# GpSimd waits for its transfers at every second tile while the last layer's rows are dispatched

### What is the reference?

```python
def moe(x, Wg, W1, W2, W3):                      # in the mixing branch
    probs = jax.nn.softmax(flat @ Wg, axis=-1)
    topp, topi = jax.lax.top_k(probs, TOPK)      # TOPK = 2, E = 8
    ...
    for e in range(E):
        h = jax.nn.silu(flat @ W1[e]) * (flat @ W3[e])
        out = out + cw[:, e:e + 1] * (h @ W2[e])

def _moe(t, gate_w, gate_b, mlp1_w, mlp1_b, mlp2_w, mlp2_b):   # in the gating branch
    top_v, top_i = jax.lax.top_k(t @ gate_w + gate_b, K)       # K = 2
    ...
        h = _swiglu(t @ w1 + b1)
        y = h @ w2 + b2
        return (acc + we[:, None] * y, None)
```

### What does the change do?

GpSimd waits, after the return of every odd tile from 3 to 17, until all sends and returns that it has begun have landed. For this the returns are counted in groups of two tiles, where there were groups of four, over the same seven semaphores; so GpSimd also waits, ahead of every even tile from 14, for the returns of the group that used the semaphore last, and VectorE waits for a buffer's return in groups of two.

```diff
     def returned(self, g):
 
         every = len(self.row_out)
-        return self.row_out[g % every].at(sum(min(4, self.TILES - 4 * k) for k in range(g % every, g + 1, every)) - 1)
+        return self.row_out[g % every].at(2 * (g // every) + 1)
 
     def done(self, t):
 
-        groups = -(-t // 4)
+        groups = -(-t // 2)
         return [self.returned(g) for g in range(groups - len(self.row_out), groups)]
...
             m = t - 4
             if m >= 0:
-                if m % 4 == 0 and m >= self.RETURNS:
-                    v.wait_ge(*self.returned((m - self.RETURNS) // 4))
+                if m % 2 == 0 and m >= self.RETURNS:
+                    v.wait_ge(*self.returned((m - self.RETURNS) // 2))
                 v.wait_ge(*self.prod2.at(m))
...
         for t in range(self.TILES):
             if t >= self.SEND:
                 take(send, 2)
+            if t % 2 == 0 and t >= 2 * len(self.row_out):
+                g.wait_ge(*self.returned(t // 2 - len(self.row_out)))
             ys = n.ys[3] if self.ffn(t) else n.ys[2]
             g.wait_ge(*self.to.at(t))
             g.wait_ge(*self.y.at(t))
             g.indirect_dma_start(ys[:, :], bass.IndirectOffsetOnAxis(ap=n.back_to[:, t:t + 1], axis=0), self.yb[t % self.RETURNS], None,
-                                 bounds_check=ys.shape[0] - 1, oob_is_err=False).then_inc(*self.row_out[t // 4 % len(self.row_out)].up())
+                                 bounds_check=ys.shape[0] - 1, oob_is_err=False).then_inc(*self.row_out[t // 2 % len(self.row_out)].up())
+            if t % 2 and self.SEND <= t < self.SEND + NT:
+                g.wait_ge(*self.sent.sent.at(2 * (t - self.SEND) + 1))
+                g.wait_ge(*self.returned(t // 2))
             yield
```

### What does the profiler show before the change?

One profiled execution on the slowest core, in us unless ns is written; L12 is line 12 of the kernel. 1 busy time (PEld: TensorE's weight loads), 2 busy tenths in 40 slices (PEclk: granted clock), 3 DMA queues, 4 the chain that ended last, 5 costly groups with the idle time before them and its releaser, 6 DMA issues. The chain is left out here.

```text
span 898.3 us, 14398 instructions
## 1 busy us (share of the span) xinstructions
PE 675.3 (75%) x4255; PEld 506.7 (56%) x4255; DVE 587.5 (65%) x1621; ACT 396.3 (44%) x951; POOL 287.2 (32%) x300
## 2 busy tenths in 40 slices
PE   4889957762588739705996779899997669979890
PEld 3889834752566628605885657556664435546560
DVE  5566558646779822177666655789993688953884
ACT  3200324553554313304453433577776535546562
POOL 2253125360000056500100000245542047777661
PEclk9999969785699959956998578999998879989995
DMA  9993001221100042035500832122221013222514
GB/s 288 225 229 167 1 10 48 53 56 47 47 1 1 0 34 26 24 94 214 226 0 11 196 91 79 27 74 81 80 59 26 12 43 83 79 73 73 171 57 140
DMA packets 79561, 72.90 MB, mean 81 GB/s; under 512 B 9617, under 2 KB 73884, under 8 KB 78976
## 3 DMA queue, kind: packets, MB, share of 16 engines
q1 hardware_dynamic: 70112, 58.57, 24.7%
q0 software_dynamic: 7072, 12.38, 5.5%
q10 hardware_dynamic: 2304, 1.05, 0.4%
HBM read 42.83 MB, written 27.42 MB: 78 GB/s over the span
## 5 line engine op out<-in xcount | busy, mean ns | idle before, releaser
L3390 POOL DMA_INDIRECT ys<-work,back_to x78 | 79.9, 1025 | 66.9 <-DVE work L3362 37.3
L2490 DVE TENSOR_REDUCE work<-banks 128x2 f32<-128x512 f32 x128 | 82.7, 682 | 10.5 <-PE banks L2481 9.9
L3296 PE MATMUL banks<-weights,work 128*128 x156 | 84.9, 628 | 0.0
L2481 PE MATMUL banks<-work 96*128 96x256 bf16 x256 | 48.6, 274 | 8.5 <-DVE work L2490 5.0
L1183 POOL DMA_INDIRECT g<-rows,back_to x16 | 15.3, 957 | 122.9 <-DVE back_to L1901 118.3
L3277 PEld LDWEIGHTS banks<-consts,work 128*128 128x128 f32 x156 | 19.1, 144 | 62.7 <-DVE work L3352 34.7
L809 POOL DMA_INDIRECT xs<-t,idx x48 | 49.2, 1026 | 15.4 <-issue 11.0
L3288 PE MATMUL banks<-weights,work 128*128 x312 | 52.3, 292 | 0.2 <-ACT work L3321 0.2
L2894 PE MATMUL banks<-work 99*128 99x256 bf16 x256 | 47.6, 272 | 1.4 <-issue 1.4
L3288 PEld LDWEIGHTS banks<-weights,work 128*128 128x128 f32 x312 | 42.5, 197 | 2.6 <-issue 1.0
L872 PE MATMUL banks<-consts,g 128*128 128x128 f32 x32 | 7.4, 426 | 46.4 <-DVE g L415 46.4
(11 more groups left out here) (500 smaller groups left out, 1954.5 us busy)
## 6 DMA issues: line engine op xcount, KB each, us to landing
weights<-in_w SPq DMA_DIRECT2D x1, 6668.0 KB, 19.6
work<-xs SPq DMA_DIRECT2D x101, 64.5 KB
xs<-zero SPq DMA_DIRECT2D x2, 2580.0 KB, 32.4
weights<-in_w SPq DMA_DIRECT2D x1, 4569.5 KB, 34.8
weights<-in_r SPq DMA_DIRECT2D x1, 2950.5 KB, 26.2
weights<-in_w SPq DMA_DIRECT2D x1, 2124.5 KB, 11.6
ys<-zero SPq DMA_DIRECT2D x1, 2048.0 KB, 27.5
g<-ys SPq DMA_DIRECT2D x8, 256.0 KB, 4.0
```

Of the source, the lines that this page charges most:

```text
L2481: ins = pe.matmul(ps[:, r * NS:(r + 1) * NS], q[0:self.ROWS, h * NS + r * 128:h * NS + r * 128 + 128], k[0:self.ROWS, h * NS:(h + 1) * NS] ...
L2490: v.tensor_reduce(self.mxb[:, 2 * h:2 * h + 2], self.n.bank(bank).rearrange("p (r n) -> p r n", r=2), AX, ALU.max, negate=True).then_inc(* ...
L3296: pe.matmul(self.mid(t), self.hT[t % 4], w1[:, bass.ds(off[t] * 4, 512)], start=True, stop=True).then_inc(*self.prod1.up())
L3390: g.indirect_dma_start(ys[:, :], bass.IndirectOffsetOnAxis(ap=n.back_to[:, t:t + 1], axis=0), self.yb[t % self.RETURNS], None, bounds_chec ...
```

### How fast was the old version?

| what | value |
|---|---|
| time, median of 3 runs | 913.92 us (912.99 to 917.5) |
| time of the profiled execution | 899.64 us |
| its span | 898.3 us |
| TensorE busy | 675.3 us (75%) |
| VectorE busy | 587.5 us (65%) |
| ScalarE busy | 396.3 us (44%) |
| GpSimd busy | 287.2 us (32%) |
| GpSimd busy from 740 to 780 us | 30.53 us of 40 |
| first and last start of the 32 sends | 729.9 and 792.0 us |

### What did the forecast say?

GpSimd's transfer starts were taken as the bound: seven drains at 1.3 us make 9.2 us, less 0.42 us gives 8.8 us, taken as 9.5 us with slower wake-up. Forecast 923.5 us, between 919 and 929 us; slower by over 0.5%: 0.86.

### What happened to the run time?

New time over old: 1.017, so slower.

| | before | after |
|---|---|---|
| time, median of 10 runs each | 915.43 us (901.35 to 922.49) | 926.25 us (920.89 to 933.18) |
| ratio | | 1.017 (95% interval 1.0112 to 1.0229) |
| profiled execution: time, span | 899.64, 898.3 us | 924.24, 922.9 us |
| 32 sends, first start to last start | 62.1 us | 74.9 us |
| TensorE's wait for tile 39's rows | 5.9 us | 19.0 us |

The account below looks back on a forecast made before the run.

Parts of the forecast that it names:

- GpSimd bounds the stage, and its last send gates tile 39: Dispatch of the last layer's rows: GpSimd starts a transfer every 1.28 us; TensorE idles 5.91 us for tile 39's rows.
- A drain takes 2.6 us where a step takes 1.28 us, so seven cost 9.2 us: At seven drains ahead of the last send: each waits for a landing, 1.3 us more per drain, 9.2 us in all.
- the allowance for a slower wake-up in my 9.5 us: GpSimd's restart after drains: somewhat slower wake-up than assumed, so 9.5 us taken instead of 8.8 us.
- at most 2.9 us: After the sixteenth send (759.28): the instruction waiting for its landing began at 762.21, at most 2.9 us on.
- The wait ahead of the seventeenth send is over by then and gives 0.42 us back: GpSimd ahead of the seventeenth send: the existing 0.42 us wait is already over, reducing 9.2 to 8.8 us.
- Nothing behind absorbs it, and nothing is added: After the last send: tile 39's successors follow TensorE's pace to the end; the returns' added wait is shorter than their lead.
- The finer groups only move a wait that is over: Waits on groups of returns: finer groups only move a wait that is already over; no cost counted.
- Rival: fewer transfers at a time land sooner, and the time falls to 911 us: GpSimd's transfers: drains mend a full queue, landings and issue shorten, tile 39 starts 3 us sooner; no separate chance given.
- 8.8 us in my sum: Delay of the sends: seven drains at 1.3 us make 9.2 us, less 0.42 us given back, before the slower wake-up.

### Why was the prediction right in its direction and short in its size?

The main cause is the stop at each drain (GpSimd begins nothing until all that it has begun has landed), on a GpSimd that bounds the stage. The 32 sends, the transfers that fill the table of rows, take 74.9 us instead of 62.1 us from the first start to the last, so TensorE gets the rows of tile 39, the first that needs them, later and stands idle for them 19.0 us instead of 5.9 us. With the drains taken out and the rest of the change left in, these are 62.1 and 5.9 us again and the time is 1.0027 (0.9995 to 1.0058) of the kernel before, where the whole change has 1.017 (1.0112 to 1.0229).

- **GpSimd bounds the stage, and its last send gates tile 39.** Right. Four drains ahead of the last send lengthened the sends by 7.8 us, TensorE's wait by 7.3 us and the stage by 8.7 us; four drains behind the last send left the sends and that wait alone.
- **A drain takes 2.6 us where a step takes 1.28 us, so seven cost 9.2 us.** This is the step that failed: the term was mis-sized. Seven drains cost 12.8 us: 2.06 us for the one at which GpSimd rewrites the row indices, and 1.79 us for each of the others. The landing was as forecast: I took 2.29 us, and with drains at tiles 3, 7, 11 and 15 alone the chain has 2.38 and 2.19 us at two of them. Short was the time from the landing to the next start: my 2.6 us has room for the 0.30 us that lie between two transfers which wait for nothing, and the allowance for a slower wake-up in my 9.5 us was 0.7 us for all seven. The chain over those two drains shows 0.71 and 0.86 us at each. My other reading, "at most 2.9 us", wasn't a bound either: the plain drains took 3.00 to 3.30 us. The profile of the kernel before had such a number in the first of these lines, where the first send starts 0.90 us behind the end of the copy that it waits for, but it had another in the second:

```profile
729.89 1.00 POOL L809 DMA_INDIRECT xs<-t,idx  x1 [0.90 <-POOL t L799]
...
762.85 1.07 POOL L809 DMA_INDIRECT xs<-t,idx  x1 [0.28 <-POOL t L803]
```

The send of the second line waits for the rewritten indices and starts 0.28 us behind them. So the 0.30 us didn't apply behind a drain, but not every wait costs 0.8 us more; what decides it stays open.
- **The wait ahead of the seventeenth send is over by then and gives 0.42 us back.** Wrong: nothing came back. The drain does cover that wait, but from that return to the next send it is 4.35 us where it was 2.29 us, so this drain cost the most. The rewriting of the indices starts 3.63 us behind the return, 0.3 to 0.6 us later than the send behind a plain drain does; the landing isn't in the trace, so the reason isn't shown.
- **Nothing behind absorbs it, and nothing is added.** Right, as far as single profiles tell: from the last send to the end it is 107.0 us where it was 106.3 us, and 105.4 us with the drains taken out. The returns kept their lead: the last one that the load of the first results needs starts at 847.5 us and lands some 2.1 us later, and that load starts at 854.7 us.
- **The finer groups only move a wait that is over.** Right: the interval of the kernel that has them alone holds 1, and its sends take 62.1 us.
- **Rival: fewer transfers at a time land sooner, and the time falls to 911 us.** Returns did land a little sooner, 2.3 us in the median instead of 2.5 us, but so they did with the drains taken out (2.3 us), so the drains aren't shown to be the reason. It bought nothing: ahead of the last send GpSimd waits for a landing only once in the kernel before, for 0.42 us, and the time rose.

The predicted 923.5 us is 9.6 us, or 1.05%, above the 913.92 us that I started from. The measured median is 926.25 us, inside my 919 to 929 us; the kernel before had 915.43 us then, and the ratio of 1.017 on 913.92 us gives 929.5 us, just outside. The two medians are 10.8 us apart, close to my 9.6 us, but that is no support for my drain: the sends alone became 12.8 us longer. With 12.8 us in place of 8.8 us in my sum the time would have been 926.7 us, or 1.4%, inside the interval. The stage is 13.5 us longer than before, and 14.5 us longer than with the drains taken out; what lies between that and the 15.5 us of the ratio or the 10.8 us of the medians is within the interval (10.2 to 20.9 us) and isn't explained here.

On the landing, the Trainium skill has the same size: "DMA: Bandwidth & Descriptors", section "Anatomy of one DMA — SWDGE (gpsimd) path", gives about 2.0 us plus the bytes at 436 GB/s for a transfer that GpSimd issues, and most of it as the wait for the target's write receipt. By it an estimate for these 64 KB is 2.15 us; the chain's 2.19 to 2.38 us agree. The Trainium skill's "Perfetto Trace Analysis", section "DMA Instruction — SWDGE (GPSIMD)", says that such an instruction ends in the profile with its last descriptor, not with its data: here the return of 902.63 us ends after 0.98 us and lands after 2.08 us, and a drain waits for the second of these.

### What carries over to other kernels?

An engine that issues transfers one behind the other hides their landing; a wait for the last one lays it bare. Price such a wait as landing plus restart minus the usual step, here 2.3 + 0.8 - 1.28 us, and don't take the restart from the gap between two instructions that follow each other. A place where the engine really waited is a better source, but give it as a range: two such places in the profile before had 0.28 and 0.90 us. Then count only the waits ahead of the transfer that somebody needs; for those behind it, look for the slack and for what else the DMA engines do at that time.

### What did the runs show of the hardware that was not expected?

- GpSimd needed 0.71 to 0.86 us from the landing of a transfer to the start of the next one when it had waited for it, against 0.30 us from the end of one transfer's instruction to the start of the next without a wait. It was 0.52 us once, where the landing came just as GpSimd's own instruction ended, and 0.28 us behind its own rewriting of the indices.
- A drain is not of one length: 2.9 to 3.3 us mostly, 3.9 us once with four drains ahead of the last send, and 4.36 and 6.14 us while loads of 256 KB were under way.
- Executions differ by more before the changed stage than the change is worth: the first send started at 729.9 us in an execution of 899.6 us, and at 739.1 to 750.7 us in the five other profiles, of 911.4 to 925.9 us, with the same code ahead of it.
